# A cleared DRAM buffer for each chunk of a counting sort, with keys as lanes and one-hots built 1 + 2 + 1

## What was changed

Each chunk has a DRAM buffer of its own size, and each is cleared: those of chunks 0 and 1 when they were before, that of chunk c (2 to 5) from step A0[c-1] + 4 on, where A0[c] is the first step of chunk c. No buffer is used twice. The key that travels with a row in column 64 is now the lane p and no longer j * 128 + p. A group's one-hots compare the lanes with the loaded column itself; the subtraction of the table `bt_sb` is gone, and so are that table, its two inputs and the wide matmuls that made it. The one-hots of a group are made in three instructions of 1, 2 and 1 tiles, where there were two of 2 tiles, placed between the four additions.

```diff
-BUF = (0, 1, 2, 1, 2, 1)
-TILES = [max(GN[c] * GRP for c in range(NCH) if BUF[c] == b) for b in range(3)]
+TILES = [n * GRP for n in GN]
...
+FILLS = {A0[c - 1] + 4: c for c in range(2, NCH)}
...
 def scatter(c, m):
...
-                if m == A0[c] and c < 3:
-                    pool.wait_ge(s_zfill[c], 64)
-                elif m == A0[c]:
-                    pool.wait_ge(s_sp, G0[c - 1])
+                if m == A0[c]:
+                    pool.wait_ge(s_zfill[c % 3], 64 * (c // 3 + 1))
...
-            def zero_fill(b):
+            def zero_fill(c):
-                view = sorted_dram[b].rearrange("(p r) c -> p (r c)", p=P)
-                w = TILES[b] * EW // 4
+                view = sorted_dram[c].rearrange("(p r) c -> p (r c)", p=P)
+                w = TILES[c] * EW // 4
                 n = min(k for k in range(1, w + 1) if w % k == 0 and w // k <= G * P)
                 for k in range(4):
                     act.dma_start(view[:, k * w:(k + 1) * w].rearrange("p (r c) -> p r c", r=n),
                                   big_b.rearrange("p g n -> p (g n)")[:, 0:w // n].unsqueeze(1).to_broadcast([P, n, w // n])
-                                  ).then_inc(s_zfill[b], 16)
+                                  ).then_inc(s_zfill[c % 3], 16)
...
-                if m == A0[1] + 4:
-                    zero_fill(2)
+                if m in FILLS:
+                    zero_fill(FILLS[m])
...
 def table_sums(c):
                 t_.matmul(banks[2][0:NB, 0:1], gcum_f[0:1, c % 2, :], ones_f[0:1, 0:1], start=True, stop=True)
-                t_.matmul(banks[2][0:NB, 1:2], more_f[0:1, c % 2, :], ones_f[0:1, 0:1], start=True, stop=True
...
-                t_.matmul(banks[3][:, 0:n], minus_f[0:NB, :], cmp_sb[0:NB, 0:n], start=True, stop=True)
-                t_.matmul(banks[2][:, 0:n], gq_sb[:, 1:2].to_broadcast([NB, P]), cmp_sb[0:NB, 0:n], start=True, stop=True
+                t_.matmul(banks[3][0:1, 0:n], ones_f[0:NB, 0:1], cmp_sb[0:NB, 0:n], start=True, stop=True
...
-                ch(v_.scalar_tensor_tensor(out=v_all[:, at], in0=sj_all[:, at], scalar=float(P), in1=dst_p[:, at],
-                                           op0=ALU.mult, op1=ALU.add))
+                ch(v_.tensor_copy(v_all[:, at], dst_p[:, at]))
...
-                v_.tensor_tensor(away[:, n % 2, :], es_sb[:, n % 4, :, AW], bt_sb[:, at:at + GRP], ALU.add
-                                 ).then_inc(s_away, 1)
...
-            def group_onehots(n, h):
+            def group_onehots(n, u0, u1):
+
+                if u0 == 0:
+                    dve.wait_ge(s_es[n % 4], 16 * (n // 4 + 1))
+                ins = v_.tensor_tensor(
+                    oh_step[:, n % 2, u0:u1, :], iota_ps.unsqueeze(1).to_broadcast([P, u1 - u0, P]),
+                    es_sb[:, n % 4, u0:u1, AW].unsqueeze(2).to_broadcast([P, u1 - u0, P]), ALU.is_equal)
...
             def next_group(n, c):
                 blocks = blocks_of(n - 2, c)
                 add(n - 2, 0, blocks)
-                sources_from(n, c)
+                group_onehots(n, 0, 1)
                 add(n - 2, 1, blocks)
-                group_onehots(n, 0)
+                group_onehots(n, 1, 3)
                 add(n - 2, 2, blocks)
-                group_onehots(n, 1)
+                group_onehots(n, 3, 4)
                 add(n - 2, 3, blocks)
```

More of the change, by code:

```diff
@@ L52 @@
 HW = OW // 2
-FAR_ROW = float(1 << 20)
 DST_FROM, DST_TO = 8, A0[NCH - 1] - 2
@@ L93, in sem @@
             return ctx.enter_context(nc.semaphore(name))
-        sorted_dram = [nc.dram_tensor(f"sorted_dram{b}", (TILES[b] * P, EW), F32, kind="Internal").ap() for b in range(3)]
+        sorted_dram = [nc.dram_tensor(f"sorted_dram{c}", (TILES[c] * P, EW), F32, kind="Internal").ap() for c in range(NCH)]
         z_dram = nc.dram_tensor("z_dram", (NPAD, ZW), F32, kind="Internal").ap()
@@ L110, in gnn_kernel @@
         ones_b = sb("ones_b", [P, P], BF16)
-        minus_f = sb("minus_f", [P, P])
         w1_sb = sb("w1_sb", [P, HID])
@@ L157, in gnn_kernel @@
         oh_step = zg_flat[:, 0:2 * GRP * P].rearrange("p (r u n) -> p r u n", r=2, u=GRP)
-        away = sb("away", [P, 2, GRP])
         signs = sb("signs", [P, NB])
@@ L167, in gnn_kernel @@
         cmp_sb = z_flat[:, o_t:o_t + SMAX]
-        bt_sb = z_flat[:, o_t + SMAX:o_t + 2 * SMAX]
-        tmp_row = z_flat[:, o_t + 2 * SMAX:o_t + 3 * SMAX]
         b_i = sb("b_i", [1, SMAX], I32)
@@ L197, in gnn_kernel @@
         iota_h, turns = trow, gmax
-        nb_sb, more_f, gcum_f = [t.rearrange("p k d -> p (k d)")[:, 0:2 * NB].rearrange("p (k b) -> p k b", k=2)
-                                 for t in (mom, mabs, msign)]
-        gran_i, gran_f, first_f, end_f = tmp_i[:, 0:NB], tmp_m[:, 0:NB], tmp_m2[:, 0:NB], tmp_m2[:, NB:2 * NB]
+        nb_sb, gcum_f = [t.rearrange("p k d -> p (k d)")[:, 0:2 * NB].rearrange("p (k b) -> p k b", k=2)
+                         for t in (mom, msign)]
+        gran_i, gran_f, first_f = tmp_i[:, 0:NB], tmp_m[:, 0:NB], tmp_m2[:, 0:NB]
         cat_a = oh_all.rearrange("p s c -> p (s c)").bitcast(F32)
@@ L265, in gnn_kernel @@
         s_sp = sem("s_sp")
-        s_away = sem("s_away")
         s_add = sem("s_add")
@@ L439, in load_group @@
                 sp.dma_start(es_sb[:, n % 4, :, :],
-                             sorted_dram[BUF[c]][t0 * P:(t0 + GRP) * P, :].rearrange("(u p) c -> p u c", p=P)
+                             sorted_dram[c][t0 * P:(t0 + GRP) * P, :].rearrange("(u p) c -> p u c", p=P)
                              ).then_inc(s_es[n % 4], 16)
@@ L556, in _ @@
                 chain(g_.memset(ea_sb[:, s, :, D:AW], 1.0))
-            chain(g_.memset(minus_f[:, :], -float(P)))
             chain(g_.tensor_scalar(iota_h[:, :], iota_f[:, :], -0.5, None, ALU.add))
@@ L569, in scatter @@
                     g_.indirect_dma_start(
-                        out=sorted_dram[BUF[c]][:, :],
+                        out=sorted_dram[c][:, :],
                         out_offset=bass.IndirectOffsetOnAxis(ap=idx[:, m % 4, g:g + 1], axis=0),
@@ L892, in table_sums @@
                 pe.wait_ge(s_step_in, 2 * c + 1)
-                t_.matmul(banks[2][0:NB, 0:1], gcum_f[0:1, c % 2, :], ones_f[0:1, 0:1], start=True, stop=True)
-                t_.matmul(banks[2][0:NB, 1:2], more_f[0:1, c % 2, :], ones_f[0:1, 0:1], start=True, stop=True
+                t_.matmul(banks[2][0:NB, 0:1], gcum_f[0:1, c % 2, :], ones_f[0:1, 0:1], start=True, stop=True
                           ).then_inc(s_step_out, 1)
                 pe.wait_ge(s_step_in, 2 * c + 2)
-                t_.matmul(banks[3][:, 0:n], minus_f[0:NB, :], cmp_sb[0:NB, 0:n], start=True, stop=True)
-                t_.matmul(banks[2][:, 0:n], gq_sb[:, 1:2].to_broadcast([NB, P]), cmp_sb[0:NB, 0:n], start=True, stop=True
+                t_.matmul(banks[3][0:1, 0:n], ones_f[0:NB, 0:1], cmp_sb[0:NB, 0:n], start=True, stop=True
                           ).then_inc(s_step_out, 1)
@@ L1190, in bases @@
                 ch(v_.tensor_tensor(first_f[:, :], gcum_f[:, k, :], gran_f[:, :], ALU.subtract))
[L1191 to L1194, removed]
                 ch(v_.scalar_tensor_tensor(out=first_f[:, :], in0=first_f[:, :], scalar=float(P), in1=base[:, :, 0],
@@ L1204, in tables @@
                 dve.sem_inc(s_step_in, 1)
-                ch(v_.tensor_scalar(tmp_row[:, 0:n], iota_s[:, 0:n], float(P), lane[:, 0:1], ALU.mult, ALU.add))
                 dve.wait_ge(s_step_out, 2 * c + 1)
-                ch(v_.tensor_copy(gq_sb[:, :], banks[2][0:NB, 0:2]))
+                ch(v_.tensor_copy(gq_sb[:, 0:1], banks[2][0:NB, 0:1]))
                 v_.tensor_scalar(cmp_sb[0:NB, 0:n], iota_s[0:NB, 0:n], gq_sb[:, 0:1], None, ALU.is_ge
@@ L1210, in tables @@
                 dve.wait_ge(s_step_out, 2 * c + 2)
[L1211 to L1215, removed]
+                v_.tensor_copy(b_i[0:1, 0:n], banks[3][0:1, 0:n]).then_inc(s_tabl, 1)
                 dve.wait_ge(s_tabl, c + 1)
@@ L1233, in add, with begin_group @@
                                  ).then_inc(s_add, 1)
-            def sources_from(n, c):
-                at = (n - G0[c]) * GRP
-                dve.wait_ge(s_es[n % 4], 16 * (n // 4 + 1))
-                v_.tensor_tensor(away[:, n % 2, :], es_sb[:, n % 4, :, AW], bt_sb[:, at:at + GRP], ALU.add
-                                 ).then_inc(s_away, 1)
-            def group_onehots(n, h):
[L1244 to L1247, removed]
+            def group_onehots(n, u0, u1):
[4 more added lines that the diff above has]
+                    es_sb[:, n % 4, u0:u1, AW].unsqueeze(2).to_broadcast([P, u1 - u0, P]), ALU.is_equal)
+                if u1 == GRP:
                     ins.then_inc(s_so, 1)
-            def begin_group(n, c):
-                sources_from(n, c)
-                group_onehots(n, 0)
-                group_onehots(n, 1)
+            def begin_group(n):
+                group_onehots(n, 0, GRP)
             def next_group(n, c):
@@ L1308, in _ @@
```

(6 more changed lines are left out.)

## What the kernel has to compute

```python
aggr_msg = jax.ops.segment_sum(edge_attr, row, num_segments=x.shape[0])   # row = src
h = relu(concat([h, aggr_msg]) @ W1 + b1);  x = x + (h @ W2 + b2)
...
z = h @ W_fc.T;  z_src = z[src];  z_dst = z[dst]
a = z_src @ blk[0] + z_dst @ blk[K] + ex @ w_e + moments
att = where(a > 0, a, SLOPE * a)
w = softmax of att over the edges of each dst
out = segment_sum(w[:, None] * (z_src + ez), dst)
```

## The kernel as it stood

| | before |
|---|---|
| median of 3 runs | 4420.79 us |
| the profiled execution's own time | 4422.76 us |
| its span | 4420.8 us |
| PE busy | 2299.4 us (52%) |
| VectorE (DVE) busy | 2958.2 us (67%) |
| ScalarE (ACT) busy | 2103.8 us (48%) |
| GpSimd (POOL) busy | 3021.7 us (68%) |
| moved by DMA | 307.17 MB, mean 69 GB/s |
| mean granted TensorE clock | 0.548 |

### Profiler output for the unedited kernel

How to read it: one execution, slowest core, us unless ns; L and a number is a source line. 1 busy time by engine, 2 the same in 40 slices (tenths; PEclk the granted TensorE clock), 3 DMA queues, 4 the chain that set the end, 5 groups by cost and what they waited for, 6 DMA issues and landing times.

```text
span 4420.8 us, 58185 instructions
## 1 busy us (share of the span) xinstructions
PE 2299.4 (52%) x12022; PEld 1864.6 (42%) x12023; DVE 2958.2 (67%) x9033; ACT 2103.8 (48%) x8934; POOL 3021.7 (68%) x3168
## 2 busy tenths in 40 slices
PE   3426666666777788777888333333333333333332
PEld 1115444554666566566877232222222222222222
DVE  6726555556666777766665677777777777777776
ACT  1648778777787788322022333333333333333332
POOL 2766777777777777777002777777777777777774
PEclk7556555556555555555568555555555555555555
DMA  9273333333434344344315222222222222222223
GB/s 297 53 194 75 80 73 84 81 83 82 93 92 93 90 101 100 86 104 94 69 34 35 35 37 36 36 35 36 35 36 35 36 35 36 35 36 35 36 35 81
DMA packets 716071, 307.17 MB, mean 69 GB/s; under 512 B 647668, under 2 KB 647796, under 8 KB 715641
## 3 DMA queue, kind: packets, MB, share of 16 engines
q1 hardware_dynamic: 596893, 153.45, 18.4%
q0 software_dynamic: 100352, 105.37, 11.8%
q10 hardware_dynamic: 18524, 45.30, 3.3%
HBM read 198.83 MB, written 104.81 MB: 69 GB/s over the span
## 4 chain that ended last, share of the span: by engine, by line
POOL 45%; issue 18%; PE 10%; ACT 9%; DVE 7%; DMA 6%; ACTq 2%; SPq 1%; DVEq 1%; POOLq 0%
POOL zg L596 28%; POOL sorted_dram L569 17%; PE half_banks L907 6%; DMA z_sb<-sorted_dram 3%; ACT z_sb L645 3%; ACT ohp L661 2%; ACT ohj L663 2%; DMA sorted_dram<-ea_sb,idx 2%; ACT half_banks L767 1%; PE half_banks L1054 1%; DVE work L1232 1%; ACTq L613 1%; PE half_banks L989 1%; DVE half_banks L1562 0%; DVE work L1592 0%
## 5 line engine op out<-in xcount | busy, mean ns | idle before, releaser
L569 POOL DMA_INDIRECT sorted_dram<-ea_sb,idx x1568 | 1522.2, 971 | 567.9 <-issue 459.0
L596 POOL DMA_INDIRECT zg<-z_dram,idx x1568 | 1490.7, 951 | 609.1 <-issue 608.2
L907 PE MATMUL half_banks<-z_sb,zg 128*128 128x65 f32 x4336 | 985.1, 408 | 518.1 <-DVE work L1232 465.8
L907 PEld LDWEIGHTS half_banks<-z_sb,zg 128*128 128x128 f32 x4336 | 933.5, 318 | 691.4 <-DVE zg L1245 668.2
L767 ACT ACTIVATE half_banks<-half_banks,f_s 128x80 f32<-128x80 f32 x1568 | 358.5, 316 | 779.6 <-DVE half_banks L1562 779.6
L1065 PE MATMUL low_banks<-ident,f_top 128*80 128x128 f32 x196 | 85.3, 435 | 1066.2 <-DVE f_top L1595 1066.2
L661 ACT ACTIVATE ohp<-trow,zg 128x128 bf16<-128x128 f32 x1568 | 477.1, 386 | 265.2 <-PE half_banks L885 265.2
L645 ACT ACTIVATE z_sb<-z_sb 128x98 f32<-128x98 f32 x1568 | 419.8, 269 | 352.3 <-DVE z_sb L1169 282.0
L1232 DVE TENSOR_TENSOR work<-work,half_banks 128x65 f32 x2168 | 467.2, 216 | 127.5 <-PE half_banks L907 63.0
L1065 PEld LDWEIGHTS low_banks<-ident,f_top 128*80 128x80 f32 x196 | 28.0, 143 | 1104.3 <-DVE f_top L1595 1104.3
L1239 DVE TENSOR_TENSOR away<-z_sb 128x4 f32<-128x4 f32 x542 | 86.3, 159 | 556.0 <-DMA z_sb<-sorted_dram 555.5
(11 more groups left out here) (277 smaller groups left out, 3274.4 us busy)
## 6 DMA issues: line engine op xcount, KB each, us to landing
z_sb<-sorted_dram SPq DMA_DIRECT2D x542, 132.0 KB
ea_sb<-in_edge_attr_dram SPq DMA_DIRECT2D x195, 256.0 KB
sorted_dram<-ea_sb,idx POOLq DMA_INDIRECT x1568
zg<-z_dram,idx POOLq DMA_INDIRECT x1568
sorted_dram<-big_b ACTq DMA_DIRECT2D x4, 3729.0 KB, 39.5
sorted_dram<-big_b ACTq DMA_DIRECT2D x4, 3597.0 KB, 32.0
f_t<-t_dram SPq DMA_DIRECT2D x196, 40.0 KB, 2.9
sorted_dram<-big_b ACTq DMA_DIRECT2D x4, 1881.0 KB, 23.5
```

What stands on the lines that cost most here:

```text
L569: g_.indirect_dma_start(out=sorted_dram[BUF[c]][:, :], out_offset=bass.IndirectOffsetOnAxis(ap=idx[:, m % 4, g:g + 1], axis=0), in_=ea_sb[ ...
L596: g_.indirect_dma_start(out=zg[:, s, g, 0:ZW], out_offset=None, in_=z_dram[:, :], in_offset=bass.IndirectOffsetOnAxis(ap=idx[:, s, g:g + 1 ...
L907: ins = t_.matmul(banks[4 + n % 2][:, u * AW:(u + 1) * AW], oh_step[:, n % 2, u, :], es_sb[:, n % 4, u, 0:AW], start=True, stop=True)
```

## Measured

The edit cost 1.1% of the run time.

The changed kernel takes 4469.54 us (median of 6 runs, 4468.10 to 4476.71); the kernel before beside it 4420.87 us (4418.66 to 4423.32). The ratio is 1.0112, with a 95% interval of 1.0099 to 1.0125: some 49 us slower.

A forecast was written before the change was run, and what follows sets the result against it. GpSimd's scatter issue was taken to bound the kernel up to about 2109 us, then TensorE until 2266 us. Three added fills at 70 us less 5 us of gains gave about 4486 us; predicted 4484 us, range 4452 to 4515.

The forecast's parts named there:

- The bound: Up to about 2109 us: GpSimd bounds the kernel, issuing 1,568 indirect scatters at about 1.26 us each; VectorE sets neither stage.
- The main cost: Added fills of chunks 3, 4 and 5 (14.7, 12.6, 10.9 MB): priced by bytes from the old second fill, 70 us.
- The start: Fill of chunk 1: shrinks from 14.7 to 12.0 MB, worth some 4 us.
- The tail: Last 81 groups, until 2266 us: TensorE sets the pace; lighter VectorE work gains at most 2 us, perhaps 1 us.
- The sum: Whole kernel: 4421 + 70 - 5, about 4486 us; 4484 us predicted, slower 0.92.
- The way to the other side: Later fills: run in unneeded transfer time, hidden by GpSimd's lead; with lighter VectorE and smaller chunk 1 fill, 4412 us; faster 0.05.

## Afterwards

### Why the prediction was right, and which of its terms were off

**The bound was read rightly.** Up to the last scatter the kernel is bound by GpSimd's issuing, one indirect scatter each 1.26 us; VectorE's lighter work could not speed that up. With the shared buffers put back under the new VectorE program, and stale rows not excluded, the kernel was 0.13% faster than before (ratio 0.9987).

**The main cause was named: clearing the three added buffers.** 38.2 MB are written in three bursts in the middle of the scatter. In each, the 16 DMA engines are full, and a 132 KB load of sorted rows takes 23 to 31 us where one without a burst took 2.52 us. VectorE waits for the rows, ScalarE for VectorE, and GpSimd uses up its lead and then waits: together 67.1 us more around the three fills. ScalarE also stands 25.3 us in issuing chunk 3's fill and 11.6 and 10.8 us in the next two. With the four transfers of a fill issued one a step, 0.37 us each, a load was still waited for 22.7 us, but GpSimd's waits fell from 65.1 to 36.3 us. That change also broke up the burst, so how much of the other 29 us is ScalarE's was not separated.

The six cleared buffers alone, put into the kernel before with the old one-hots, made it 1.46% slower; spreading the same bytes over 22 steps a chunk made the changed kernel 0.41% faster than the kernel before. The prediction priced the fills at 70 us, from the one burst that the kernel before already had (28 us for 15.3 MB), scaled by bytes. The scaling held within the changed kernel (26.8, 21.3 and 19.0 us for 14.7, 12.6 and 10.9 MB). That the total came within 3 us is in part luck: the same three fills cost 78 us in another measurement, with the old one-hots, and there the burst that both kernels have was dearer too (36.3 us against 31.2).

**The start was sized too small.** Chunk 1's fill shrinks from 14.7 to 12.0 MB. The prediction gave 4 us for it; GpSimd waits 10.8 us less there (63.3 to 52.5). Other kernels bear it out: 66.1 and 66.5 us in two with the old size, 53.7 and 54.3 us in two with the new size on the same chip. The step that missed is the scaling by bytes, which at 28 us for 15.3 MB gives 5 us for 2.7 MB. What shrank with GpSimd's wait is the time that ScalarE stands in issuing this fill, from 26.1 to 14.8 us (30.0 and 29.5 against 15.9 and 17.7 in the four other kernels). The fill has 19% fewer bytes, but 3,072 runs in place of 5,632; which of the two shortens the issuing was not tried apart.

**The tail was sized too small, by a misread row.** The prediction held that VectorE does not set the tail and allowed at most 2 us, because TensorE's matmuls were idle only 2.0 of 160 us there, and put in 1 us. The gain is 3.9 us: 160.5 us from the last scatter to the last group before, 156.6 after, and the same pair in the other kernels (160.5 and 160.6 with the old one-hots, 156.5 to 156.7 with the new ones). The idle time stood in the row of the weight loads, which from the last scatter on waited 7.3 us for VectorE's one-hots; the row of the matmuls hid it. In the changed kernel they wait 2.4 us. That an earlier first one-hot tile does this is argued from these rows; whether the split 1 + 2 + 1 or the missing subtraction does it was not tried apart.

**The sum.** The terms gave +65 us, the forecast was +63, measured +48.7. Of GpSimd's waits: +67.1 for the three fills (70 forecast), -10.8 at the start (-4), the rest +3.7. The scatter's own busy time and gaps, and a start 0.8 us earlier, take 6 us off, which gives +53.9 at the last scatter. The tail takes 3.9 off (1), the stages behind it, which the change does not touch, 2.3 (0): +47.7 in the traces. The bound and the main cost held; two small gains were read too small, one by a rate that did not apply and one by the wrong row.

**The way to the other side** was that the fills would run in transfer time that nobody needs, giving 4412 us. As bursts they do not. Spread out they do: the kernel with the spread fills took 4421.22 us where the kernel before took 4439.61.

### What to carry to other kernels

A large transfer that nobody waits for is not free when it is issued at once: it fills all DMA engines for tens of microseconds, and every small load on the path waits its turn. Cut it into pieces, one a step of the loop, and keep the sum of both streams well below what the engines move; here 149 GB/s left the bounding engine its 15.12 us of work in 20, and after a burst of 304 and 318 GB/s it had 6.23. Price such a change from a burst that the trace already has, and look for idle time of TensorE in the row of the weight loads too.

### What the runs showed of the hardware

- Issuing is not always cheap. With two transfers of 3.6 MB just issued, the third and fourth held ScalarE for 12.65 and 14.01 us; one issue a step took 0.37 us each. Chunk 1's fill held ScalarE 26.1 us as 14.7 MB in 5,632 runs of 654 elements and 14.8 us as 12.0 MB in 3,072 runs of 979. With chunk 3's number of runs and 64 elements in each, the longest of the four issues took 4.05 us.
- 11,968 more packets with 3.0 MB cost nothing that could be measured (ratio 1.0003), although a slice of 20 us showed a DMA share of 1.32, at 111 GB/s. GpSimd kept 15.13 us of work in it.
- The price of a burst varies between measurements far more, in proportion, than the kernel does: in the stretch of the same 15.3 MB fill GpSimd waited 25.4 to 36.3 us, while the kernel before took between 4407 and 4440 us.
